# Call lists reordered, an earlier warm-up, first projections high half first, contiguous input layouts

## The edit

- The lists of all four compute engines are put in another order; `MASKED`, `EXPS`, `HIGHS`, `LOWS`, `LOWS_BY_POOL` and `SPARE_FROM` follow. In TensorE's list, blocks of scores, of values and of `XPV` stand side by side more often.
- TensorE's first warm-up is 12 products on `causal` that wait for one memset (of zeros), which GpSimd now does first, in place of 8 on `ident` behind all constants.
- The Q and K projections of element 0 (and those begun ahead of it) wait for the high half of their weights, do the two products with it, and wait for the low half before the third.
- The host lays inputs, weights and the output out so that what one DMA moves is contiguous in each partition.

```diff
-            for z in (ident, causal):
+            for z in (causal, ident):
                 pool.memset(z[:, :], 0.0).then_inc(pool_set.sem, 1)
...
+            pe.wait_ge(pool_set.sem, 1)
+            for _ in range(WARM):
+                pe.matmul(pt_ps[0][:, 0:P], causal[:, 0:P], causal[:, 0:P], start=True, stop=True)
             pe.wait_ge(pool_set.sem, SETS)
             tm1, t0, t1, t2, t3, t4, t5 = turns_with(turn)
-            t0.warm(0, 2)
-            t0.warm(0, 5)
-            t0.warm(0, 3)
-            t0.warm(0, 0)
             tm1.fill("nQ0")
             tm1.fill("nK0")
-            t0.fill("aK1")
+            t0.fill("aQ1")
             t0.scores(0)
-            t0.fill("aQ1")
             t0.fill("aQ2")
+            t1.fill("aXK")
+            t0.fill("aXK")
             t0.scores(1)
             t0.transposed("a", 0)
             t0.fill("aQ3")
+            t0.fill("aK1")
             t0.fill("aV1")
             t0.fill("aV0")
             t0.transposed("a", 1)
             t0.scores(2)
+            t0.values("a", 0)
             t0.transposed("a", 2)
-            t1.fill("aXK")
-            t0.values("a", 0)
             t0.values("a", 1)
             t0.scores(3)
...
-                    if b <= 2:
+                    if kind[0] in "QK" and b + (name[0] == "n") <= 0:
+                        for n in NEEDS[name]:
+                            pe.wait_ge(w_high.sem, after(HIGHS, n))
+                    elif b <= 2:
                         weights_in(name)
...
+                            if b + (name[0] == "n") <= 0:
+                                for k in range(KD):
+                                    for n in range(2):
+                                        pe.matmul(two[:, i, :], parts[0][:, k, m], xT_s[n][:, k, :],
+                                                  start=k == 0 and n == 0, stop=False)
+                                weights_in(name)
+                                for k in range(KD):
+                                    ins = pe.matmul(two[:, i, :], parts[1][:, k, m], xT_s[0][:, k, :],
+                                                    start=False, stop=k == KD - 1)
+                                continue
...
-                sp.dma_start(xT_in[:, :, :], xT[b].rearrange("(k p) s -> p k s", p=P)).then_inc(xT_loaded.sem, 16)
+                sp.dma_start(xT_in[:, :, :].rearrange("p k s -> p (k s)"), xT[b]).then_inc(xT_loaded.sem, 16)
...
-                sp.dma_start(weights[n][2].bitcast(weights[n][0].dtype), weights[n][0]).then_inc(staged[n].sem, 16)
+                sp.dma_start(weights[n][3].bitcast(weights[n][0].dtype), weights[n][0]).then_inc(staged[n].sem, 16)
...
+        "wq": striped(wq, 2 * P, 4 * P), "wk": striped(wk, 2 * P), "wv": striped(wv), "wo": striped(wo),
```

More of the change, by code:

```diff
@@ L434, in decoder_layer @@
         waited = ctx.enter_context(nc.semaphore("waited"))
-        weights = []
+        arrays = {"wq": wq, "wk": wk, "wv": wv, "wo": wo, "xwq": xwq, "xwkv": xwkv, "xwo": xwo, "wg": wg, "wu": wu,
+                  "wd": wd}
+        weights, taken_from = [], {"xwkv": KD * XE}
         def piece(w, halves_of, k, cols, place):
-            rows = w.rearrange("(k p) n -> p k n", p=P)[:, k, cols]
-            place = place.rearrange("p (k n) -> p k n", k=rows.shape[1])
-            weights.append((rows, [part[:, k, cols] for part in halves_of], place))
+            parts = [part[:, k, cols] for part in halves_of]
+            size = parts[0].shape[1] * parts[0].shape[2]
+            at = taken_from.get(w, 0)
+            taken_from[w] = at + size
+            view = place.rearrange("p (k n) -> p k n", k=parts[0].shape[1])
+            weights.append((arrays[w][:, at:at + size], parts, view, place))
         HALF = KD * S
@@ L446, in decoder_layer @@
         chances = SX[:, :, :, :].rearrange("p t h v -> p (t h v)")[:, 0:2 * HALF]
[L447 to L450, removed]
+        piece("wq", wq_s, every, slice(0, S), QX[:, 0:HALF])
+        piece("wk", wk_s, every, slice(0, S), QX[:, HALF:2 * HALF])
+        piece("wk", wk_s, every, slice(S, KE), QP[:, 0:HALF])
+        piece("wq", wq_s, every, slice(S, 2 * S), QP[:, HALF:2 * HALF])
         AT_ONCE = len(weights)
-        piece(wq, wq_s, every, slice(2 * S, HE), chances)
-        piece(wv, wv_s, every, every, rows[:, :])
+        piece("wq", wq_s, every, slice(2 * S, HE), chances)
+        piece("wv", wv_s, every, every, rows[:, :])
         EARLY = len(weights)
[L456 to L462, removed]
+        piece("xwkv", xwv_s, every, every, QX[:, :])
+        piece("xwq", xwq_s, every, every, QP[:, :])
+        piece("wo", wo_s, slice(0, 4), every, chances)
+        piece("wo", wo_s, slice(4, 8), every, rows[:, :])
+        piece("xwo", xwo_s, every, every, QX[:, :])
+        for w, parts, k, n, place in (("wg", wg_s, 0, 1, rows), ("wg", wg_s, 1, 1, chances), ("wu", wu_s, 0, 1, QP),
+                                      ("wu", wu_s, 1, 1, gated), ("wd", wd_s, 0, 3, QP), ("wd", wd_s, 3, 3, gated)):
             piece(w, parts, slice(k, k + n), every, place[:, 0:HID])
@@ L516, in load_contexts @@
                     sp.wait_ge(ctx_low.sem, ctx_low.at(2 * j - 3, 1))
-                for n in range(2):
-                    sp.dma_start(ctx_in[:, j % 2, :, n, :], ctxT[2 * j + n].rearrange("(k p) v -> p k v", p=P))\
-                        .then_inc(ctx_loaded.sem, 16)
+                sp.dma_start(ctx_in[:, j % 2, :, :, :].rearrange("p k n v -> p (k n v)"), ctxT[j])\
+                    .then_inc(ctx_loaded.sem, 16)
             def body(it, before):
@@ L820, in _ @@
             t0.transposed("a", 3)
-            t0.fill("aXK")
-            t0.values("a", 2)
+            t1.fill("aQ1")
             t0.fill("nK0")
@@ L825, in _ @@
             t0.transposed("a", 4)
-            t1.fill("aQ1")
+            t0.values("a", 2)
             t0.values("a", 3)
@@ L832, in _ @@
             t0.values("a", 4)
+            t0.values("a", 5)
             t1.transposed("o", 6)
             t1.fill("oXV")
-            t1.scores(1)
-            t0.values("a", 5)
             t1.transposed("o", 7)
             t1.fill("aQ3")
-            t1.fill("aV1")
+            t1.scores(1)
             t1.values("o", 6)
             t1.values("o", 7)
+            t1.transposed("a", 0)
             t1.fill("aV0")
-            t1.transposed("a", 0)
             t1.scores(2)
             t1.transposed("a", 1)
+            t1.fill("aV1")
             t1.fill("oOUT1")
-            t1.fill("nQ0")
             t1.fill("oOUT0")
+            t1.transposed("a", 2)
             t1.values("a", 0)
-            t1.transposed("a", 2)
             t1.values("a", 1)
             t1.scores(3)
+            t1.transposed("a", 3)
+            t1.fill("nQ0")
             t1.fill("nK0")
-            t1.transposed("a", 3)
-            t2.fill("aQ1")
-            t1.transposed("a", 4)
             t1.values("a", 2)
             t1.values("a", 3)
+            t1.fill("oT10")
             t1.fill("oT11")
-            t1.fill("oT10")
+            t1.transposed("a", 4)
             t2.scores(0)
-            t2.fill("aK1")
+            t2.fill("aQ1")
             t1.transposed("a", 5)
+            t1.fill("oXQ1")
+            t1.fill("oXQ0")
             t1.values("a", 4)
-            t1.fill("oXQ0")
-            t1.fill("oXQ1")
             t1.values("a", 5)
@@ L870, in _ @@
             t2.scores(1)
+            t1.fill("oSIM10")
             t2.transposed("o", 7)
-            t1.fill("oSIM10")
+            t2.fill("aQ3")
+            t2.fill("aQ2")
+            t2.fill("aK1")
+            t2.fill("aV0")
+            t2.fill("aV1")
+            t2.transposed("a", 0)
             t2.values("o", 6)
             t2.values("o", 7)
-            t2.fill("aV0")
-            t2.fill("aQ3")
-            t2.fill("aQ2")
-            t2.fill("aV1")
+            t2.scores(2)
+            t1.fill("oT201")
             t1.fill("oT200")
-            t2.transposed("a", 0)
-            t1.fill("oT201")
-            t2.scores(2)
+            t2.transposed("a", 1)
+            t1.fill("oT211")
             t1.fill("oT210")
-            t1.fill("oT211")
-            t2.transposed("a", 1)
-            t1.fill("oXPV0")
-            t1.fill("oXPV1")
             t2.values("a", 0)
             t2.values("a", 1)
+            t1.fill("oXPV1")
+            t1.fill("oXPV0")
             t2.scores(3)
-            t3.fill("aQ1")
-            t2.fill("fXOUT")
-            t2.fill("oOUT0")
-            t2.transposed("a", 2)
-            t2.fill("nK0")
-            t2.transposed("a", 3)
-            t2.fill("nQ0")
-            t2.fill("oOUT1")
+            t2.transposed("a", 2)
+            t2.fill("fXOUT")
+            t2.transposed("a", 3)
+            t2.fill("oOUT0")
+            t2.fill("oOUT1")
+            t2.fill("nK0")
+            t2.fill("nQ0")
+            t3.fill("aQ1")
             t2.fill("oXV")
+            t2.fill("oT10")
             t2.transposed("a", 4)
-            t2.fill("fT3")
```

(361 more changed lines are left out.)

365 lines of the change are left out of this document (172 added, 193 removed), and 74 rows, old and new, of tables (EXPS, GEN_ITEMS, MASKED).

## The program it belongs to

```python
def attn(x):                                  # 16 query heads, 8 key/value heads of 64, causal
    q, k, v = x @ W_Q, x @ W_K, x @ W_V       # 256 tokens, model width 256
    z = softmax(causal(q k^T / 8)) v
    return z @ W_out + b_out
def xattn(x, ctx, mask):                      # 8 heads of 64; each token attends to the first
    xn = layer_norm(x, ln_w, ln_b)            # 5 of 77 context rows that its mask admits
    ...
    return softmax(sim) v @ Wout
def ffn(x):                                   # hidden width 768, integer weights / 127
    return (silu(x @ wg) * (x @ wu)) @ wd
x = norm(x + attn(x)); x = norm(x + xattn(x, ctx, mask)); x = norm(x + ffn(x))
```

## Where the time went without the edit

| | before |
|---|---|
| median of 3 runs | 265.96 us |
| profiled execution, its time | 265.32 us |
| its span (slowest core) | 263.5 us |
| TensorE busy | 248.7 us (94%) |
| VectorE busy | 207.5 us (79%) |
| ScalarE busy | 183.7 us (70%) |
| GpSimd busy | 49.3 us (19%) |
| chain of waits: TensorE | 81% |
| chain of waits: VectorE, DMA, ScalarE, issue | 6%, 4%, 3%, 3% |
| DMA packets | 11168; under 512 B 2816, under 2 KB 9344 |
| granted TensorE clock, slowest core | 0.995 |

### Profiler output for the unedited kernel

One profiled execution on the slowest core, in us unless ns is written; L12 is line 12 of the kernel. 1 busy time (PEld: TensorE's weight loads), 2 busy tenths in 40 slices (PEclk: granted clock), 3 DMA queues, 4 the chain that ended last, 5 costly groups with the idle time before them and its releaser, 6 DMA issues.

```text
span 263.5 us, 6160 instructions; the slowest of 8 cores (261.2 to 263.5 us)
## 1 busy us (share of the span) xinstructions
PE 248.7 (94%) x2118; PEld 221.7 (84%) x2118; DVE 207.5 (79%) x731; ACT 183.7 (70%) x524; POOL 49.3 (19%) x77
## 2 busy tenths in 40 slices
PE   6899999999999999999899998999999999899891
PEld 6778898779888788999689896999999999789891
DVE  3387769757699999999987998786789958975762
ACT  3599999999989889828687779617864271572240
POOL 1000031042020000311102114103170121343161
PEclk9999999999999999999999999999999999999997
DMA  5995612500001800000200000012000000000101
GB/s 127 257 313 126 161 62 60 136 19 4 0 2 26 212 0 4 0 0 4 52 2 1 2 1 2 0 42 53 2 2 2 26 16 0 0 2 1 42 3 42
DMA packets 11168, 11.93 MB, mean 45 GB/s; under 512 B 2816, under 2 KB 9344, under 8 KB 11136
## 3 DMA queue, kind: packets, MB, share of 16 engines
q1 hardware_dynamic: 11136, 11.51, 15.7%
HBM read 10.46 MB, written 1.05 MB: 44 GB/s over the span
## 4 chain that ended last, share of the span: by engine, by line
PE 81%; DVE 6%; DMA 4%; ACT 3%; issue 3%; SPq 1%; POOL 1%; POOLq 0%; DVEq 0%; ACTq 0%
PE gen L565 32%; PE s_ps L565 12%; PE s_ps L732 8%; PE z_ps L779 7%; DMA SX<-in_wq 4%; PE pt_ps L756 3%; PE z_ps L781 3%; PE pt_ps L761 3%; PE pt_ps L757 3%; PE gen L674 2%; PE gen L684 2%; PE gen L688 2%; PE s_ps L688 2%; ACT SM L1143 1%; PE s_ps L656 1%
## 5 line engine op out<-in xcount | busy, mean ns | idle before, releaser
L1143 ACT ACTIVATE SM<-SM,least 128x128 f32<-128x128 f32 (+1 forms) x128 | 56.9, 452 | 1.2 <-DVE least L1711 1.1
L1711 DVE CUSTOM_DVE_ANT_0 SM<-s_ps,causal 128x128 f32<-128x128 f32 (+1 forms) x128 | 38.0, 353 | 6.5 <-PE s_ps L732 3.7
L1051 ACT ACTIVATE PT<-pt_ps 128x512 f32<-128x512 f32 (+1 forms) x64 | 28.8, 485 | 9.6 <-PE pt_ps L757 6.9
L1725 DVE TENSOR_SCALAR SM<-SM,total 128x256 f32<-128x256 f32 (+1 forms) x128 | 33.4, 325 | 1.1
L732 PE MATMUL s_ps<-KT,QT 64*128 64x256 f32 (+1 forms) x256 | 25.3, 337 | 0.6 <-ACT QT L1051 0.6
L1143 ACT ACTIVATION_READ_ACCUMULATOR SM<-SM,least 128x1 f32 x128 | 25.2, 197 | 0.0
L2097 POOL TENSOR_TENSOR H_lo<-gated,H_hi 128x256 fp32r<-128x256 f32 x18 | 13.1, 731 | 46.4 <-ACT H_hi L1051 46.4
L732 PEld LDWEIGHTS s_ps<-KT,QT 64*128 64x128 f32 x256 | 18.1, 187 | 4.2 <-issue 1.9
L779 PE MATMUL z_ps<-PT,Vt 128*64 128x256 f32 x128 | 21.0, 399 | 0.1
L565 PE MATMUL gen<-xTs_hi,wq_hi 128*128 128x256 f32 x64 | 19.4, 303 | 0.2 <-DVE wq_lo L1525 0.2
L565 PE MATMUL gen<-xTs_lo,wq_hi 128*128 128x256 f32 x64 | 18.3, 286 | 0.0
(11 more groups left out here) (276 smaller groups left out, 809.5 us busy)
## 6 DMA issues: line engine op xcount, KB each, us to landing
xT_in<-in_xT SPq DMA_DIRECT2D x4, 256.0 KB, 5.4
x_in<-in_x SPq DMA_DIRECT2D x4, 256.0 KB, 3.6
out<-rows SPq DMA_DIRECT2D x4, 256.0 KB, 2.4
SX<-in_wq SPq DMA_DIRECT2D x1, 512.0 KB, 9.3
rows<-in_wv SPq DMA_DIRECT2D x1, 512.0 KB, 10.2
xwk<-in_xwkv SPq DMA_DIRECT2D x1, 512.0 KB, 11.1
QX<-in_xwkv SPq DMA_DIRECT2D x1, 512.0 KB, 9.7
QP<-in_xwq SPq DMA_DIRECT2D x1, 512.0 KB, 8.3
```

Source lines behind the costliest of these rows:

```text
L1051: return act.activation(o, i, ACT.Copy)
L1143: ins = act.activation(part, part, ACT.Exp, scale=-1.0, bias=least[:, i % 4, n:n + 1], accum_out=total[:, i % 4, n:n + 1])
L1711: ins = dve.tensor_tensor_reduce(SM[:, i % 4, at:at + keys], s_ps[bank][:, col:col + keys], causal[:, S - keys:S], -SCALE, -3 * NEG, ALU.a ...
L1725: ins = dve.tensor_scalar(part, part, total[:, i % 4, n:n + 1], None, ALU.mult)
```

## Forecast, written ahead of the run

TensorE, almost without a gap from about 22 us to the tail, bounds the kernel; 265.96 us less 2.2 at the start and 1.3 from joined part-array groups gives 262.5 us, range 258.8 to 265.6.

## On the chip

Change in run time: +1.4%.

The changed kernel is slower: 269.49 us against 265.79 us (medians of four executions each), a ratio of 1.0138 (95% interval 1.0104 to 1.0172).

The account below looks back on a forecast made before the run.

Parts of the forecast that it names:

- the sum: Whole kernel: 265.96 us less 2.2 us at the start and 1.3 us for joined groups gives 262.5 us.
- The tail is nearly unchanged.: End of the kernel: almost no change expected, so no time was added or taken off for it.
- Whole-row loads should lift that dip.: Start: queue's 83 to 113 GB/s around 5 us would rise; third wq load some 4 us earlier, half counted on.
- The longer warm-up: Start of TensorE: twelve products end near 6.9 us, later than wq_lo at 6.0; pays only if the clock rises sooner.
- The prediction's way to the slower side: Loads no sooner, first projection 0.8 us late, second scores waiting, softmax engines starved: about 268 us; chance of slower 0.10.
- Seven groups at 0.15 to 0.2 us are 1.3 us.: TensorE's list: part-array groups fall from 35 to 28, each saving 0.15 to 0.2 us, 1.3 us together.
- The two aXK and aQ2, moved ahead of the second scores: Start of TensorE: these fill its idle time before the second scores; part of the 2.2 us off the start.

## Afterwards

### Why the prediction was wrong

The prediction was 262.5 us (258.8 to 265.6), 0.76 for faster; measured were 269.49 us against 265.79. The main cause of the measured outcome has two parts of like size, and neither was in the sum: the warm-up products of the last two turns were moved, which costs about 3.0 us, and the contiguous layouts made the first weights land later, which costs about 2.8 us (each good to some 1.3 us). With these two undone the kernel is at 0.9922 of the time before, so that the remaining changes together gain about 2.1 us; 3.0 + 2.8 - 2.1 = 3.7 us is the measured difference. No run takes the order of the lists, the early warm-up and the high-half-first projections apart. The traces place their gain: with the two undone the first scores begin when they did before (12.5 us against 12.6), and from the second scores to the last values the kernel needs 183.3 us against 186.8, a stretch in which the order of the lists is what differs.

- **"The tail is nearly unchanged."** This step failed. The products are the same, but of eleven calls that keep TensorE at work while it waits, those ahead of the last feed-forward went from three to one, those ahead of the last down projection from three to none, and those behind the last product from one to five. With these calls alone put back, the ratio to the kernel before fell from 1.0138 to 1.0026; with them alone moved in the kernel before, it rose to 1.0103. Two things happen. With less work in the pauses the granted clock falls: 0.66 in the windows around both products on the slowest core, where the down projection's 24 matmuls took 4.6 us against 3.1 us with the calls put back. And five calls at the end let TensorE finish some 2.2 us after its last product instead of 0.4; the instruction fetch that follows its end then meets the last store, which took 4.1 us instead of 2.3 on that core. With four of the five calls removed every core's store took 2.0 to 2.2 us and the time fell by about 1.75 us, which leaves about 1.2 us for the clock. The Trainium skill, "Runtime: NRT & Kernel Launch", section "Instruction fetch mechanics", says that engines refill their instructions in blocks of 16 KiB by DMA and that this is mostly hidden; the trace agrees with the size (one packet of 0.02 MB), and shows a place where it is not hidden: nothing comes after the last store, so what delays it delays the end.

- **"Whole-row loads should lift that dip."** This failed, with the sign turned. The forecast had the third wq load land some 2 us sooner when each partition's part of a load lies in one piece. It took 8.8 us in the mean of the eight cores against 8.3 before (the 9.33 us that the sum started from was the slowest core's alone, and there it took 9.5), and the first wq load, on which the first projection waits, took 5.6 us instead of 3.6. The sum took 2.2 us off the start; the second scores came 2.2 us later in the mean. The first scores began at 14.2 us in the mean (13.1 us on the slowest core), where 11 had been forecast from 12.85. The Trainium skill, "Perfetto Trace Analysis", section "DMA Optimizations", says that larger DMA sizes use HBM's bandwidth better; the trace agrees later in the kernel (the second load of xT took 4.3 us in the mean against 5.4) and not at the start, where all three loads of wq took longer.

- **The longer warm-up.** The forecast had it end near 6.9 us, past the first weights; it ended at 6.58 us on the slowest core, and the weights came later still. Its condition, that the clock rises sooner, did come true: the first projection's matmuls start 0.21 us apart on five of eight cores before and 0.12 us apart on seven of eight after. But the pause behind the warm-up was 1.80 us on the slowest core, against 0.20 on the slowest core before, and on four of eight cores the clock fell again before 14 us: on one in this pause, on two within the first projections behind it, on one behind a later wait for weights. In 10 to 14 us the core with the longest pause (3.3 us) ran at 0.50. The prediction's way to the slower side had late loads, a late first projection, late second scores and starved softmax engines, and a time of 268 us; the first three came, and it had neither the clock at the start nor the tail.

- **"Seven groups at 0.15 to 0.2 us are 1.3 us."** Groups of products that use part of the array were to be joined, each saved group worth that much. The mechanism was right, and the size about right. Between 25 and 200 us the start of a matmul that uses all of the array comes 0.25 us in the mean behind the start of one that uses 64 rows or columns of it (0.31 behind scores, 0.20 behind values), and the step the other way takes 0.21 to 0.22, against 0.117 for a step between whole-array products; 28 such groups became 23, five fewer and not seven. Summed over the steps that is 6.5 us of excess before and 5.3 after, 1.2 us less. It is part of the 2.1 us that remain when the two losses are undone; what the rest consists of stays open.

- **The two aXK and aQ2, moved ahead of the second scores,** were to fill idle time. aQ2 stood there before too; it was aQ1 that left for a place ahead of the first scores. The two aXK (key projections of the cross-attention) take 2.3 us where aQ1 took 1.5, so they hold up the scores: with start and tail as before, the first scores were 0.1 us early and the second ones 0.8 us late.

### What to carry to other kernels

Matmuls that compute nothing are part of the schedule: when a list is reordered, read where each of them went, since three in a pause held the clock here where one or none did not, and those behind the last product only move the engine's end, and its next instruction fetch, towards the last store. Judge a new layout of loads by when the first piece lands that everything waits for, not by the rate of the queue, and compare a load on the same core or over all cores, not between the slowest cores of two kernels. When a change mixes a gain in the middle with edits at both ends, compare the same event on all cores at several points of the span; here that set apart the loss at the start, the gain in the middle and the loss at the end before anything was run.

### What the runs showed of the hardware

- An instruction fetch of 16 KB (one packet) that falls into a store of 256 KB lengthens it to 3.4 to 4.6 us, with rows of 1 KB as of 2 KB. That was so where the fetch began 0.8 to 1.8 us behind the store's issue. Where it began ahead of the issue, the store took 2.0 to 2.5 us, and where it began only with the store's last packets, 1.8 to 2.1 us behind the issue, 2.3 to 2.6 us. In the changed kernel the fetch began 1.8 to 3.1 us behind TensorE's last instruction.
- On core 0 of the changed kernel the granted clock was full through each pause and half within the next product: it fell at the start of the last feed-forward, after a pause of 3.2 us (243.0 to 246.2) with four transposes and one warm-up call in it, and again 1 us into the down projection, after an idle pause of 1.8 us. With three calls in each pause it held on every core until the last product was done. The fallen level is 1.2 of 2.4 GHz.
- The warm-up on zeros raised the clock as the one on the identity did. Its 24 records start 0.21 us apart at first; on the three cores where they take under 5 us (4.4 at the least) they are 0.11 us apart by the end. The granted clock of the profile reads 1.00 in all of this stretch, so that here only the starts tell the level.
- The first wq load (256 KB, issued second, 1.2 to 1.3 us into the span) takes 2 us longer from issue to landing with rows of 2 KB than with rows of 1 KB, in three kernels against three (means of eight cores). The runs don't show why.
